# Five or six buffers for the row tiles of a mixture-of-experts layer on one core

**Profiler page.** How to read it: one execution, slowest core, us unless ns; L and a number is a source line. 1 busy time by engine, 2 the same in 40 slices (tenths; PEclk the granted TensorE clock), 3 DMA queues, 4 the chain that set the end, 5 groups by cost and what they waited for, 6 DMA issues and landing times.

```text
span 365.2 us, 5542 instructions
## 1 busy us (share of the span) xinstructions
PE 278.2 (76%) x1546; PEld 219.8 (60%) x1546; DVE 259.6 (71%) x782; ACT 212.4 (58%) x411; POOL 160.7 (44%) x181
## 2 busy tenths in 40 slices
PE   6579999999675404978999799899999998994000
PEld 3368889797474302856777577676676776772000
DVE  2978989999989596014777668677777776673097
ACT  3478999879576400006776667666776776680000
POOL 4000000773777777700265646556545564566300
PEclk9959999999885555996999999999999999998555
DMA  7699256550175358154457665666656757700395
GB/s 225 202 359 265 87 193 230 190 173 31 48 242 170 139 190 271 54 185 174 138 162 210 195 251 190 218 219 206 226 183 226 256 164 218 254 31 1 121 374 194
DMA packets 30964, 68.13 MB, mean 187 GB/s; under 512 B 6758, under 2 KB 11134, under 8 KB 27862
## 3 DMA queue, kind: packets, MB, share of 16 engines
q1 hardware_dynamic: 25056, 59.14, 48.6%
q0 software_dynamic: 4992, 8.54, 6.9%
q10 hardware_dynamic: 886, 0.10, 0.2%
HBM read 46.26 MB, written 23.33 MB: 191 GB/s over the span
## 4 chain that ended last, share of the span: by engine, by line
PE 24%; DMA 20%; DVE 19%; issue 13%; ACT 11%; POOL 9%; SPq 2%; POOLq 1%; DVEq 0%; ACTq 0%
DMA parts<-V,WORK 9%; DMA WORK<-lists 6%; PE bank L740 5%; POOL lists L374 5%; DMA WORK<-w 4%; POOL parts L383 4%; PE bank L916 2%; PE bank L919 2%; DVE ARENA L1403 2%; PE bank L917 2%; ACT XS L557 2%; ACT V L499 2%; PE bank L905 2%; PE bank L904 2%; PE bank L903 2%
## 5 line engine op out<-in xcount | busy, mean ns | idle before, releaser
L383 POOL DMA_INDIRECT parts<-V,WORK x92 | 91.9, 999 | 94.0 <-DVE V L1413 72.4
L580 ACT ACTIVATE ARENA<-bank,WB 128x512 f32<-128x512 f32 x92 | 63.4, 689 | 86.1 <-PE bank L905 80.3
L374 POOL DMA_INDIRECT lists<-XS,POS x64 | 64.9, 1015 | 85.7 <-issue 83.4
L1395 DVE TENSOR_TENSOR HL<-ARENA,HH 128x512 fp32r<-128x512 f32 x92 | 63.3, 688 | 46.0 <-ACT HH L581 46.0
L581 ACT ACTIVATE HH<-bank,WB 128x512 fp32r<-128x512 f32 x92 | 62.6, 681 | 0.0
L916 PE MATMUL bank<-HH,WB 128*128 128x512 f32 x92 | 40.2, 437 | 0.0
L903 PE MATMUL bank<-XH,WB 128*128 128x512 f32 x92 | 37.2, 405 | 1.6 <-DVE XL L1386 1.6
L904 PE MATMUL bank<-XL,WB 128*128 128x512 f32 x92 | 37.0, 403 | 0.0
L905 PE MATMUL bank<-XH,WB 128*128 128x512 f32 x92 | 37.0, 402 | 0.0
L919 PE MATMUL bank<-HL,WB 128*128 128x512 f32 x92 | 36.4, 395 | 0.0
L917 PE MATMUL bank<-HH,WB 128*128 128x512 f32 x92 | 36.3, 395 | 0.0
(11 more groups left out here) (171 smaller groups left out, 537.2 us busy)
## 6 DMA issues: line engine op xcount, KB each, us to landing
WB<-w_split SPq DMA_DIRECT2D x23, 1028.0 KB, 5.6
w_split<-WORK SPq DMA_DIRECT2D x16, 512.0 KB, 3.2
WORK<-lists SPq DMA_DIRECT2D x23, 264.0 KB, 3.8
WORK<-w SPq DMA_DIRECT2D x16, 256.0 KB, 4.3
ARENA<-parts SPq DMA_DIRECT2D x8, 512.0 KB, 6.7
lists<-PAD SPq DMA_DIRECT2D x9, 264.0 KB, 2.8
ROWS<-mod_dram SPq DMA_DIRECT2D x1, 2240.0 KB, 10.8
X<-x SPq DMA_DIRECT2D x8, 256.0 KB, 5.4
```

The lines of the kernel that those rows point to most:

```text
L374: pl.indirect_dma_start(lists, bass.IndirectOffsetOnAxis(POS[:, k, a:a + 1].bitcast(U32), 0), XS[:, k, a, :], None, bounds_check=NULL - 1, ...
L383: pl.indirect_dma_start(parts, bass.IndirectOffsetOnAxis(at, 0), YS[:, s % YRING, q, :], None, bounds_check=2 * TOKENS - 1, oob_is_err=Fal ...
L580: nc.scalar.activation(HF[:, slot, :], bank[slot][:], ACT.Gelu, bias=bias)
L1395: v.tensor_tensor(HL[:, slot, :], HF[:, slot, :], HH[:, slot, :].bitcast(F32), ALU.subtract).then_inc(s_hl, 1)
```

**Old kernel.**

| | us |
|---|---|
| median of 3 runs | 367.98 |
| lowest, highest | 367.42, 370.57 |
| profiled execution, its own time | 366.93 |
| span of the profile | 365.2 |
| TensorE busy | 278.2 (76%) |
| VectorE busy | 259.6 (71%) |
| ScalarE busy | 212.4 (58%) |
| GpSimd busy | 160.7 (44%) |

**Task.**

```python
logits = xf @ Wg.T + bg
probs = softmax(logits)
tp, ti = top_k(probs, 2)
tp = tp / (sum(tp) + EPS_TOPK)
w = sum(one_hot(ti, 8) * tp[..., None], axis=1)
h = gelu(einsum('td,efd->tef', xf, W1) + b1)      # 128 -> 512, erf gelu
y = einsum('tef,edf->ted', h, W2) + b2            # 512 -> 128
out = einsum('ted,te->td', y, w)
return x + out
```

**Modification.** XRING goes from 5 to 6: the row ring gets a sixth buffer and a sixth semaphore, and the load for tile s waits for the scatters of tile s - 6. Six buffers of 4 x 132 elements (3168 in a partition) do not fit in WORK's 6 x 512 (3072), so WORK becomes as long as the ring, 384 bytes longer in each partition, and what is allocated behind it moves by as much.

```diff
-XRING = 5
+XRING = 6
 WRING = 3
 YRING = 3
...
-        WORK = sb("WORK", [P, 6 * TOK])
+        WORK = sb("WORK", [P, XRING * NJ * ROW])
```

**Predicted.** TensorE was taken to set the pace in the expert tiles; between 6.3 us of idle time and 8.0 us of pace, 6.7 us came off the median of 367.98, giving 361.3 us, range 359.2 to 365.2 us.

**Effect.** Change in run time: -1.4%.

| | us |
|---|---|
| median before, beside the runs of after | 369.25 (367.42 to 370.57) |
| median after | 362.40 (361.73 to 363.12) |
| ratio, 95% interval | 0.9856 (0.9808 to 0.9904) |
| run a second time beside the kernel before: medians | 367.17 and 361.04 |
| its ratio, 95% interval | 0.9841 (0.9777 to 0.9904) |

The kernel became faster by about 1.5%; the forecast was 361.3 us, in a range of 359.2 to 365.2.

A forecast was written before the change was run, and what follows sets the result against it.

The forecast's parts named there:

- TensorE's eight waits for rows: In the expert tiles between 175 and 345 us, TensorE idles 6.3 us in eight places for rows; all should go.
- The turn that just closes: Gating, scatter and load take 14.6 us, over two tiles; a sixth buffer gives each turn about 6.8 us more.
- The pace: In the 23 expert tiles TensorE sets it; 6.82 us for an undisturbed tile against 7.20 each over 21 intervals.
- 6.3 us of idle time: First sum of the gain: TensorE's idle time waiting for rows loaded from the lists, between 175 and 345 us.
- 8.0 us of pace: Second sum of the gain: 21 intervals at 6.82 us would take 143.2 us instead of 151.2.
- some waits for VectorE's results would stay: Result transposes also wait for VectorE, 3.0 us in 15 places, so some of the 8.0 us difference stays.
- all ahead of the loop keeps its length: The start is untouched, as rows 0 to 4 never waited for a buffer; no time put in for it.
- The danger that was named: Freed loads delay scatters, holding up three result buffers half a microsecond in 20 tiles: near 372 us; slower by over 1%: 0.03.

**Why the prediction was right, and what it mis-sized.**

**The main cause.** The gain is a wait that went away: the load of a tile's rows waited until the scatters of the tile five before had landed, since these read their indices in the same row buffer. With the sixth buffer a load waits for a tile older by one, TensorE's eight waits for rows (6.3 us after 175 us) are gone, and 21 tiles take 142.86 us instead of 151.20. Three kernels show that it is this wait and no companion of it. The larger working area alone, with five buffers, took 367.04 us against 368.04, ratio 1.001 (0.9969 to 1.005). Six buffers whose loads still wait for the tile five before took 367.28 us against 367.62, ratio 0.997 (0.9924 to 1.0015). Five buffers whose indices and gates are copied away, so that scatters no longer hold them, took 360.85 us against 368.04, ratio 0.9795 (0.9709 to 0.9881), with 143.29 us for the 21 tiles.

**The turn that just closes was read rightly.** The forecast took one turn from the chain of waits, gating at 266.59 us to rows landed at 281.2, 14.6 us, set it beside an undisturbed tile of 6.82 us, and concluded that one more tile of slack would cover the largest wait, 2.3 us, three times. No wait for rows was left in any of the five traces taken without the old wait: two of the kernel after, one with the sixth buffer placed apart, one with five buffers and the indices copied, one with a semaphore less. With four buffers the same turn cost 59.6 us in the 21 tiles (210.76 us against 151.20).

**The pace was read rightly.** An undisturbed tile took 6.82 us before; with the waits gone, the 21 intervals take 6.80 us on average. The forecast had two sums, 6.3 us of idle time and 8.0 us of pace, and took 6.7, as some waits for VectorE's results would stay. They did stay (2.6 us in 12 places, 3.0 in 15 before), yet the loop lost 8.3 us in the one pair of traces: the undisturbed tile held such waits already, so they were no reason to take less than 8.0. The idle sum was low, as idle time is counted from the modelled end of the matmul before. Ahead of the longest wait the two starts lie 2.70 us apart, ahead of row transposes without a wait 0.23, and counted by starts the eight waits cost 7.6 us. Over five traces with the wait and five without it, the means of the 21 intervals are 149.30 and 142.98 us, 6.3 less. The kernel before is not the same each time: its intervals took 150.32 and 151.20 us in two traces, and kernels that wait as it does took as little as 147.65.

**The step that was mis-sized: that all ahead of the loop keeps its length.** The forecast left the start at its length. The program of the first part, up to the first tile's result transposes, is the same, and still it ended at 181.28 us in the trace after, 4.2 us later than before. The freed wait cannot have done it near 100 us, as the first load that waited for scatters was issued at 190.29 us. Most of the 4.2 us lies in one step, in which TensorE does the same 36 matmul instructions. The stretches, before and then after (TensorE's busy time comes first; the granted clock stands behind POOL):

```profile
96.21:102.94 6.73, 6.54 (x36) 5.15 (x36) 5.74 (x30) 4.80 (x13) 5.36 (x5) 0.77 0.18 57
```

```profile
98.06:107.59 9.53, 9.35 (x36) 7.61 (x36) 5.73 (x30) 6.24 (x17) 7.39 (x8) 0.52 0.30 106
```

In both traces the clock stood at 0.50 when the step began. Before, it was back at 1.00 after some 3 us; after, it stayed at 0.50 nearly to the end of the step, as the stretches from 100 to 105 us show, before and then after:

```profile
100.00:105.00 5.00, 3.39 (x27) 3.03 (x26) 4.08 (x17) 4.07 (x11) 3.94 (x4) 1.00 0.50 151
```

```profile
100.00:105.00 5.00, 5.00 (x17) 3.43 (x17) 2.84 (x20) 1.96 (x6) 3.78 (x5) 0.50 0.18 57
```

At a mean clock of 0.52 instead of 0.77 the step takes 2.8 us longer. The mean first part of the five traces without the wait is 179.92 us, of the five with it 178.25, 1.7 less. So of the traces' loop gain of 6.3 us, 4.65 us are left for the whole, beside a measured 1.4 to 1.6%, some 5.3 to 5.8 us. That the median after came within 1.1 us of the forecast is in part luck: in the pair of traces the loop gained 1.6 us more than forecast, and the first part, for which nothing had been put in, took 4.2 us back.

**What stays open.** Whether those 1.7 us are chance. The first part varies for one and the same kernel: four spans of the kernel after, with loop and rest nearly constant, put it between 178.0 and 180.8 us. Whether the kernels without the wait meet the longer one more often was not shown. Neither moved addresses nor the number of semaphores explain it: the sixth buffer placed apart, with no address moved, had 179.58 us, the larger working area alone 177.96, the kernel after with one semaphore less 179.51, the kernel before with one more, which nothing uses, 179.60. Among the kernels that wait, a longer first part goes with a shorter loop (177.06 us with 151.20, 179.60 with 147.80); why was not found.

**The danger that was named did not come.** Loads freed from the scatters were to fall on them and on the weight loads. Row loads do land later after their issue, 4.8 us in the median instead of 3.8, but no engine waits for them, and the scatters land sooner. The scatters' landing times, before and then after:

```profile
DMA to landing us min/median/max: 2.1/3.2/7.0
```

```profile
DMA to landing us min/median/max: 2.1/2.5/5.8
```

**What to carry to other kernels.**

A ring's worth is read from its turn: add the pieces from the last use of a buffer to the moment at which its next content is there, and compare them with the time that the ring grants before that content is wanted. Here 14.6 us stood against little more than two tiles of 6.82 us, so the sixth buffer was worth all of the wait and the fifth some 60 us; with six no wait for rows was left, so a seventh would find none to take (that was not run). Look also for what holds a buffer longest: the place of each row, 4 bytes read by a late scatter, kept 528 bytes from being replaced, and copying it away together with the gate removed the wait as a further buffer did. For the size, the pace of undisturbed tiles (8.0 us) came nearer to the pair of traces (8.3) than the sum of idle time (6.3). Expect parts that the change does not touch to move: here by up to 4.2 us in 361.

**What was not expected of the hardware.**

A wait of TensorE can cost more than its length. With four buffers a wait of 3.95 us was followed by 5.3 us at a granted clock of 0.50, the lower of its two levels, 1.2 instead of 2.4 GHz: products of 512 columns started 0.43 us apart instead of 0.23. With five buffers a wait of 2.30 us, ahead of 209.27 us, was followed by products 0.23 us apart, and the clock of that whole tile was 1.00 (start us, us, then idle before):

```profile
206.57 0.40 PE L905 MATMUL bank<-XH,WB 128*128 128x512 f32 x1
209.27 0.66 PE L740 MATMUL bank<-IDENT,WORK 128*128 128x128 f32 x4 [2.30 <-DMA WORK<-lists]
209.68 0.48 PE L916 MATMUL bank<-HH,WB 128*128 128x512 f32 x1
209.99 0.40 PE L917 MATMUL bank<-HH,WB 128*128 128x512 f32 x1
210.23 0.40 PE L919 MATMUL bank<-HL,WB 128*128 128x512 f32 x1
```

The Trainium skill, in "TensorE: Matmul & The Clock Gate", section "HAM oscillation — how this bites in real kernels", describes loops in which matmuls wait for loads, fall back to the slower clock and begin each round cold. The trace with four buffers agrees, with 0.50 behind the wait and 1.00 ahead of it.

The same 36 matmul instructions of the first part took 9.53 instead of 6.73 us in a program that had not changed there: the clock, at 0.50 when they began in both traces, came back to 1.00 some 3 us into them in the one and near their end in the other. A trace of each kernel alone cannot tell such a shift from an effect of the change; the spans of several executions can.
